# The recurrence's output turned to tokens by features in its own stage, and added by GpSimd in the middle stage

### What is the reference?

```python
xn = _layernorm(x)                       # x: 4 x 2048 x 256, f32
# recurrence
r = sigmoid(xn @ Wa + ba); i = sigmoid(xn @ Wx + bx)
at = sigmoid(Lam) * exp(-r * log(8))
bt = sqrt(1 - at*at) * (i * xn)
y[t] = at[t] * y[t-1] + bt[t]            # an associative scan over the tokens
# attention over 4 of 16 heads that a router picks
x = x + y + attention0(xn) @ Wo + bo
xn = _layernorm(x)
x = x + attention1(xn) + channel_mix(xn) # causal attention, 16 heads; relu(k)**2 gated by sigmoid(r)
```

### Which lines change?

The recurrence gets a PSUM tile `y_ps` with one buffer and an SBUF tile `yt` with two. Two blocks behind, TensorE turns `y` into `y_ps` by eight transposes ahead of its other work of the step, ScalarE copies `y_ps` to `yt` after its other work of the step, and `yt` is stored in tokens by features, to `y0`. In the middle stage the products of `y` with the identity are gone, and GpSimd adds the block of `y0` to `x_bias` in an add of its own, right after its add of `x` and the bias. The queue of the recurrence that issues its transfers is unrolled, as the new helper `straight` does it.

```diff
--- before.py
+++ after.py
@@ -65,6 +65,17 @@
         edge(t)
 
 
+def straight(n, body, ahead, behind):
+
+    def edge(current):
+        def at(d):
+            return Step(0, current + d, n) if 0 <= current + d < n else None
+        body(at)
+
+    for t in range(-ahead, n + behind):
+        edge(t)
+
+
 def wait(e, sem, value):
 
     if isinstance(value, int) and value <= 0:
@@ -132,12 +143,12 @@
             e.wait_ge(shaped, 9)
 
 
-def recurrence(nc, x, Wa, Wx, ba, bx, Lam, xnT, yT, means, ident, passed):
+def recurrence(nc, x, Wa, Wx, ba, bx, Lam, xnT, y0, means, ident, passed):
 
 
 
     x_v = x.rearrange("b (q s p) d -> (b q) p s d", p=P, s=S)
-    yT_v = yT.rearrange("(c p) (t n) -> t p c n", p=P, n=BLOCK)
+    y0_v = y0.rearrange("(t s p) d -> t p s d", p=P, s=S)
     with ExitStack() as ctx:
         sb, pb, sem = names(nc, ctx, "recurrence")
         wa, wx = sb("wa", [P, C, D]), sb("wx", [P, C, D])
@@ -152,9 +163,10 @@
         at_raw, at = sb("at_raw", [P, C, BLOCK]), sb("at", [P, 2, C, BLOCK])
         at_sq, root = sb("at_sq", [P, C, BLOCK]), sb("root", [P, 2, C, BLOCK])
         drive = sb("drive", [P, C, BLOCK])
-        y = sb("y", [P, 2, C, BLOCK])
+        y, yt = sb("y", [P, 2, C, BLOCK]), sb("yt", [P, 2, S, D])
         turn_ps = pb("turn_ps", [P, C, BLOCK])
         gate_ps = pb("gate_ps", [P, 2, C, BLOCK])
+        y_ps = pb("y_ps", [P, S, D])
         block_sum, seq_sum = sb("block_sum", [P, C, QB]), sb("seq_sum", [P, C])
 
         weights_in = sem("weights_in")
@@ -165,13 +177,14 @@
         gates_ready, squashed, decayed = sem("gates_ready"), sem("squashed"), sem("decayed")
         clamped, squared, rooted = sem("clamped"), sem("squared"), sem("rooted")
         driven, scanned, summed = sem("driven"), sem("scanned"), sem("summed")
+        y_turned, yt_ready = sem("y_turned"), sem("yt_ready")
         xt_out, y_out = sem("xt_out", 2), sem("y_out", 2)
         block = ctx.enter_context(nc.Block())
 
         @block.sync
         def _(e):
             def body(at_):
-                load, turned_, prev = at_(3), at_(1), at_(-1)
+                load, turned_, done = at_(3), at_(1), at_(-2)
                 if load is not None:
                     s = load
                     wait(e, normed, (s.t - 1) * S)
@@ -180,16 +193,16 @@
                     s = turned_
                     e.wait_ge(xt_ready, (s.t + 1) * C)
                     e.dma_start(tokens_of(xnT, s.t), xt[:, s.slot]).then_inc(xt_out[s.slot], 16)
-                if prev is not None:
-                    s = prev
-                    e.wait_ge(scanned, (s.t + 1) * C)
-                    e.dma_start(at_step(yT_v, s.t), y[:, s.slot]).then_inc(y_out[s.slot], 16)
+                if done is not None:
+                    s = done
+                    e.wait_ge(yt_ready, s.t + 1)
+                    e.dma_start(at_step(y0_v, s.t), yt[:, s.slot]).then_inc(y_out[s.slot], 16)
 
             for w, v in ((wa, Wa), (wx, Wx)):
                 e.dma_start(w[:], v.rearrange("(c p) h -> p c h", p=P)).then_inc(weights_in, 16)
             for w, v in ((bias_r, ba), (bias_i, bx), (lam, Lam)):
                 e.dma_start(w[:], v.rearrange("(c p) -> p c", p=P), allow_slow_non_contiguous=True).then_inc(weights_in, 16)
-            pipelined(e, NBLK, 4, body, ahead=3)
+            straight(NBLK, body, ahead=3, behind=2)
             for slot in range(2):
                 e.wait_ge(xt_out[slot], 16 * NBLK // 2)
                 e.wait_ge(y_out[slot], 16 * NBLK // 2)
@@ -247,7 +260,7 @@
                     e.tensor_tensor(drive[:], drive[:], root[:, s.slot], ALU.mult).then_inc(driven, 1)
                     e.wait_ge(driven, s.t * 2 + 2)
                     e.wait_ge(clamped, s.t + 1)
-                    wait(e, y_out[s.slot], s.turn * 16)
+                    wait(e, y_turned, s.t - 1)
                     for c in range(C):
                         start = 0.0 if s.q == 0 else y[:, 1 - s.slot, c, BLOCK - 1:BLOCK]
                         e.tensor_tensor_scan(y[:, s.slot, c], at[:, s.slot, c], drive[:, c], start,
@@ -285,7 +298,7 @@
             e.wait_ge(consts, 2)
 
             def body(at_):
-                far, nxt, cur, prev = at_(2), at_(1), at_(0), at_(-1)
+                far, nxt, cur, prev, done = at_(2), at_(1), at_(0), at_(-1), at_(-2)
                 if far is not None:
                     e.wait_ge(stats, (far.t + 1) * 2 * S)
                     wait(e, inverse, far.t)
@@ -324,8 +337,13 @@
                         e.wait_ge(gates_ready, s.t * 2 * C + C + c + 1)
                         e.activation(tanh_i[:, s.slot, c], gate_ps[:, 1, c], ACT.Tanh, bias=bias_i[:, c:c + 1],
                                      scale=0.5).then_inc(squashed, 1)
-
-            pipelined(e, NBLK, 4, body, ahead=2)
+                if done is not None:
+                    s = done
+                    e.wait_ge(y_turned, s.t + 1)
+                    wait(e, y_out[s.slot], s.turn * 16)
+                    e.activation(yt[:, s.slot], y_ps[:], ACT.Copy).then_inc(yt_ready, 1)
+
+            pipelined(e, NBLK, 4, body, ahead=2, behind=2)
 
         @block.gpsimd
         def _(e):
@@ -344,7 +362,15 @@
             e.wait_ge(weights_in, 16 * 5)
 
             def body(at_):
-                nxt, cur = at_(1), at_(0)
+                nxt, cur, done = at_(1), at_(0), at_(-2)
+                if done is not None:
+                    s = done
+                    e.wait_ge(scanned, (s.t + 1) * C)
+                    wait(e, yt_ready, s.t)
+                    for j in range(S):
+                        for c in range(C):
+                            mm = e.transpose(y_ps[:, j, c * P:(c + 1) * P], y[:, s.slot, c, j * P:(j + 1) * P], ident)
+                    mm.then_inc(y_turned, 1)
                 if nxt is not None:
                     s = nxt
                     e.wait_ge(normed, (s.t + 1) * S)
@@ -365,7 +391,7 @@
                                               start=(c == 0), stop=(c == C - 1))
                             mm.then_inc(gates_ready, 1)
 
-            pipelined(e, NBLK, 4, body)
+            pipelined(e, NBLK, 4, body, behind=2)
 
 
 def route(nc, means, Wr, br, chosen, gates):
@@ -957,14 +983,14 @@
             pipelined(e, n_blocks, 2 * QB, body, ahead=2)
 
 
-def between(nc, x, o0, yT, W_o0, b_o0, Wq, Wk, Wv, bq, bk, bv, b_o1, W_r, W_k, W_v, mu_r, mu_k, ident, parts1, v1, base, passed):
+def between(nc, x, o0, y0, W_o0, b_o0, Wq, Wk, Wv, bq, bk, bv, b_o1, W_r, W_k, W_v, mu_r, mu_k, ident, parts1, v1, base, passed):
 
 
 
 
     x_v = x.rearrange("b (q s p) d -> (b q) p s d", p=P, s=S)
     o0_v = o0.rearrange("(t s p) e -> t p s e", p=P, s=S)
-    yT_v = yT.rearrange("(c p) (t n) -> t p c n", p=P, n=BLOCK)
+    y0_v = y0.rearrange("(t s p) d -> t p s d", p=P, s=S)
     parts_v = parts1.rearrange("a r b (o p) (q n) -> b q a r p o n", p=P, n=BLOCK)
     v1_v = v1.rearrange("(b g) p (q s) e -> b q g p s e", b=B, s=S)
     base_v = base.rearrange("(t s p) d -> t p s d", p=P, s=S)
@@ -980,7 +1006,7 @@
         mu, nu = sb("mu", [P, 2, C]), sb("nu", [P, 2, C])
         bo0, bo1, bias_v = sb("bo0", [P, D]), sb("bo1", [P, D]), sb("bias_v", [P, D])
         eps = sb("eps", [P, 1])
-        xin, oin, yin = sb("xin", [P, 2, S, D]), sb("oin", [P, 2, S, D]), sb("yin", [P, 2, C, BLOCK])
+        xin, oin, yin = sb("xin", [P, 2, S, D]), sb("oin", [P, 2, S, D]), sb("yin", [P, 2, S, D])
         ot = sb("ot", [P, C, BLOCK])
         x_bias, x2, x2_bias = sb("x_bias", [P, S, D]), sb("x2", [P, S, D]), sb("x2_bias", [P, 2, S, D])
         st, mv = sb("st", [P, S, 6]), sb("mv", [P, S, 2])
@@ -1035,12 +1061,12 @@
                 nxt, cur = at(2), at(0)
                 if nxt is not None:
                     s = nxt
-                    wait(e, x_biased, s.t - 1)
+                    wait(e, x_biased, s.t * 2 - 3)
                     e.dma_start(xin[:, s.slot], at_step(x_v, s.t)).then_inc(x_in[s.slot], 16)
                     wait(e, o_turned, s.t - 1)
                     e.dma_start(oin[:, s.slot], at_step(o0_v, s.t)).then_inc(o_in[s.slot], 16)
-                    wait(e, x2_summed, s.t - 1)
-                    e.dma_start(yin[:, s.slot], at_step(yT_v, s.t)).then_inc(y_in[s.slot], 16)
+                    wait(e, x_biased, s.t * 2 - 2)
+                    e.dma_start(yin[:, s.slot], at_step(y0_v, s.t)).then_inc(y_in[s.slot], 16)
                 if cur is not None:
                     s = cur
                     for a, (ready, tile) in enumerate(((hi_ready, hi), (lo_ready, lo))):
@@ -1133,15 +1159,10 @@
                 if nxt is not None:
                     s = nxt
                     e.wait_ge(ot_ready, (s.t + 1) * C)
-                    e.wait_ge(y_in[s.slot], (s.turn + 1) * 16)
                     wait(e, x2_ready, s.t)
                     for j in range(S):
                         for c in range(C):
-                            e.matmul(x2_ps[:, j], ot[:, c, j * P:(j + 1) * P], wo[:, c], start=(c == 0), stop=False,
```

(16 more changed lines are left out.)

### What does the profiler show before the change?

One profiled execution on the slowest core, in us unless ns is written; L12 is line 12 of the kernel. 1 busy time (PEld: TensorE's weight loads), 2 busy tenths in 40 slices (PEclk: granted clock), 3 DMA queues, 4 the chain that ended last, 5 costly groups with the idle time before them and its releaser, 6 DMA issues. The chain is left out here.

```text
span 4153.9 us, 78702 instructions
## 1 busy us (share of the span) xinstructions
PE 3756.8 (90%) x24496; PEld 2111.4 (51%) x24496; DVE 2937.8 (71%) x4030; ACT 2251.1 (54%) x4267; POOL 1437.3 (35%) x1842
## 2 busy tenths in 40 slices
PE   7666799999999999699993999999999999999998
PEld 3265355555555555488771444444444444444436
DVE  7744888878788886266665877777777777877731
ACT  6732345545455555334330766666666666766661
POOL 1100477777777777533320111111111111111110
PEclk9888799999999999799995999998899999989978
DMA  4358101101101100256554233333333333322207
GB/s 137 113 193 297 51 10 58 57 9 60 57 9 57 60 9 6 75 183 203 198 176 61 32 47 47 47 46 48 47 48 46 48 48 48 47 28 38 35 6 247
DMA packets 252831, 314.65 MB, mean 76 GB/s; under 512 B 65914, under 2 KB 193018, under 8 KB 240122
## 3 DMA queue, kind: packets, MB, share of 16 engines
q1 hardware_dynamic: 252410, 309.43, 28.9%
HBM read 166.11 MB, written 134.22 MB: 72 GB/s over the span
## 5 line engine op out<-in xcount | busy, mean ns | idle before, releaser
L1626 DVE TENSOR_REDUCE attend_part<-attend_item_ps 128x2 f32<-128x1024 f32 (+3 forms) x1280 | 1300.4, 1060 | 405.7 <-PE attend_item_ps L1498 270.7
L1575 ACT ACTIVATE attend_probs<-attend_score_ps 128x512 f32<-128x512 f32 (+3 forms) x2560 | 1179.2, 540 | 666.8 <-PE attend_score_ps L1526 663.9
L861 POOL TENSOR_TENSOR attend_sum_p<-attend_sum_p,attend_probs 128x512 f32<-128x512 f32 x640 | 886.3, 1412 | 231.8 <-ACT attend_probs L835 225.2
L835 ACT ACTIVATE attend_probs<-attend_score_ps,attend_scale_u 128x512 f32<-128x512 f32 x1024 | 625.1, 684 | 582.2 <-PE attend_score_ps L750 576.3
L1526 PE MATMUL attend_score_ps<-attend_qs,attend_ks 49*128 49x512 f32 (+3 forms) x2560 | 789.8, 469 | 68.8 <-DMA attend_qs<-attend_row 39.0
L1606 POOL TENSOR_SCALAR_AFFINE_SELECT attend_probs<-attend_probs 128x128 f32<-128x128 f32 x1024 | 290.5, 292 | 1591.4 <-ACT attend_probs L1575 1572.3
L884 DVE TENSOR_REDUCE attend_part<-attend_item_ps 128x1 f32<-128x512 f32 x1024 | 657.2, 685 | 122.7 <-PE attend_item_ps L760 117.8
L1498 PE MATMUL attend_item_ps<-attend_ks,attend_qs 48*128 48x512 f32 (+3 forms) x2560 | 621.3, 433 | 98.0 <-DMA attend_v<-v 54.6
L1526 PEld LDWEIGHTS attend_score_ps<-attend_qs,attend_ks 49*128 49x128 f32 x2560 | 346.9, 199 | 664.0 <-ACT attend_probs L1575 486.9
L1539 PE MATMUL attend_pv_ps<-attend_probs,attend_v 128*32 128x512 f32 (+3 forms) x5120 | 655.2, 586 | 3.2 <-ACT attend_probs L1575 2.3
L1498 PEld LDWEIGHTS attend_item_ps<-attend_ks,attend_qs 48*128 48x128 f32 x2560 | 371.2, 204 | 219.8 <-DVE attend_part L1626 122.6
(11 more groups left out here) (204 smaller groups left out, 4202.3 us busy)
## 6 DMA issues: line engine op xcount, KB each, us to landing
attend_v<-v SPq DMA_DIRECT2D x24, 1024.0 KB, 22.9
attend_qs<-parts SPq DMA_DIRECT2D x96, 256.0 KB, 8.9
attend_ks<-parts SPq DMA_DIRECT2D x96, 256.0 KB, 18.7
qk_hi<-project_hi SPq DMA_DIRECT2D x32, 512.0 KB, 4.2
qk_lo<-project_lo SPq DMA_DIRECT2D x32, 512.0 KB, 5.4
parts<-between_hi SPq DMA_DIRECT2D x32, 512.0 KB, 3.4
parts<-between_lo SPq DMA_DIRECT2D x32, 512.0 KB, 4.4
v<-between_vs SPq DMA_DIRECT2D x64, 256.0 KB, 3.0
```

The costliest lines, as they stand in the source:

```text
L835: e.activation(probs[:, x % RING, w], score_ps[:, (x * W + w) % BANKS], ACT.Exp, scale=scale_u[:, s.side, w:w + 1]).then_inc(exp_done, 1)
L861: e.tensor_tensor(sum_p[:, s.slot, w], a, probs[:, x % RING, w], ALU.add).then_inc(added_p, 1)
L1575: e.activation(probs[:, x % RING, off:], score_ps[:, x % BANKS, off:], ACT.Exp, scale=DH1 ** -0.5).then_inc(exp_done, 1)
L1626: last = e.tensor_reduce(part[:, u_ * W:(u_ + 1) * W, j, kc], bank[:, :, 0:width], AX.X, ALU.max)
```

### How fast was the old version?

| what | value |
|---|---|
| time, median of 3 runs | 4147.28 us (4140.88 to 4157.58) |
| profiled execution | 4155.63 us, span 4153.9 us |
| busy: TensorE, VectorE, ScalarE, GpSimd | 90%, 71%, 54%, 35% of the span |
| scans of the recurrence | 38.8 to 190.6 us |
| TensorE's work with the identity and `y` in the middle stage | 1745.0 to 2143.2 us |
| 60 to 80 us, in the recurrence: TensorE, VectorE, ScalarE busy | 17.34, 18.74, 18.24 of 20 us |
| 1900 to 2000 us, in the middle stage: TensorE, VectorE, ScalarE, GpSimd busy | 98.06, 63.55, 40.13, 31.51 of 100 us |
| granted clock of TensorE in these two stretches | 0.97, 1.00 |

### What did the forecast say?

The prediction took the middle stage to run at TensorE's pace with VectorE level, and the recurrence to loop through the copy: +28, +17 and about +3 us, sum +48 us or 4195 us, taken as 4190 us (4160 to 4222 us).

### What happened to the run time?

The kernel now needs 0.76% more time.

The changed kernel is slower: 4176.04 us median of 8 runs (4164.76 to 4188.73) against 4146.95 us median of 8 runs (4136.88 to 4157.58). The ratio is 1.0076 with a 95% interval of 1.0058 to 1.0093, so +24 to +39 us. The profiled execution of the changed kernel has a span of 4187.0 us; it is the slowest of the eight.

The account below looks back on a forecast made before the run.

Parts of the forecast that it names:

- the two causes: Middle stage: GpSimd's second add holds up VectorE, +28 us; recurrence: TensorE's next block waits for ScalarE's copy, +17 us.
- three terms of the sum: The sum of +48 us: middle stage +28 us, recurrence +17 us, one more turn at the end about +3 us.
- 1.9 us a block: Middle stage: GpSimd's second add of 2.4 us falls on VectorE's shares and mixes; 15 blocks, +28 us.
- What TensorE saves turns into waiting for VectorE: Middle stage: identity products, 2.4 us a block, lie ahead of TensorE's wait for VectorE's last split; removal gains nothing.
- +28 us for the stage: Middle stage: VectorE's chain gets longer by 1.9 us in each of 15 blocks through GpSimd's second add.
- the loop through the copy: Recurrence: with one y_ps buffer TensorE's block starts only after ScalarE's copy; 11.5 us against about 10.4 us, +1.1 us a block.
- +17 and +3 forecast: Recurrence: +17 us from +1.1 us in 15 blocks, and about +3 us for one more turn at the end.
- The other side: VectorE not slowed by the second add, copy hidden in ScalarE's idle time: up to 1.9 us a block back; faster 0.07.

### Why the kernel got slower, and by less than forecast

The prediction was 4190 us, +43 us, with a sum of +48 us; measured were 4176.04 us, +29 us (24 to 39). The direction and the two causes were right, and three terms of the sum were off. At the start of the last attention the changed kernel is 34.9 us late in the traces: 15.6 us from the recurrence, 21.5 us from the middle stage less 4.5 us in the way into it, and 2.4 us from the first attention.

**Main cause: GpSimd's second add stops VectorE, which sets the pace of the middle stage.** With the add the stage takes 415.0 us from its first gate (VectorE's first instruction for a block) to its last; with the add left out it takes 384.3 us. VectorE's copy of 128x2 elements in that stretch lasts 2137 ns on average while GpSimd's add runs, and 156 or 157 ns before the change, with the add left out, and with the add made by VectorE. In three blocks of 15 there is a MEMSET instead of the copy, and the first instruction behind it is held up. TensorE's second group of products starts after up to 2.5 us of waiting for VectorE. The prediction charged 1.9 us a block, from how long the first add had held up VectorE's total, and expected the stop at the shares and mixes. VectorE's stop (by how much the copy and the shares grew) is 28.9 us / 15 = 1.93 us, most of it at the tiny copy; the stage's cost is 30.7 us / 15 = 2.05 us.

With the identity products put back beside the add the stage took 413.2 us, 28.9 us more than without either, at a granted clock of 1.00 over the stage. In the changed kernel the clock was 0.98: in four of the blocks, after TensorE had waited 1.92 to 2.54 us for VectorE, it was for some microseconds partly at the lower of its two levels (1.2 GHz; 0.77 and then 0.60 of full speed in one of them), and eight matmuls that took 3.69 us at 1.00 took 5.39 us. After a wait of 2.53 us in another block they took 3.69 us, so the wait's length alone doesn't decide it. The prediction hadn't the clock in it. Made by VectorE itself the add costs as much: the stage took 416.3 us.

What the blocking is, the Trainium skill says in "SBUF — State Buffer", section "Who interferes with whom": VectorE shares one pair of its SBUF ports with GpSimd, and between a VectorE instruction in a two-port mode, or with two SBUF inputs, and a GpSimd instruction that reads SBUF the one that came first keeps the pair until it is through. The traces agree: the gate, which reads one operand from PSUM, kept its 1.22 us beside GpSimd, and the total with two SBUF operands took 1.23 us in the last block, where GpSimd does nothing beside it, and 2.3 to 3.2 us beside GpSimd's first add. The copy has one operand and was held up for up to 2.32 us; in which mode it ran no run here shows.

**"What TensorE saves turns into waiting for VectorE": right in the loop, wrong in the unrolled blocks.** This is the step that failed. TensorE's products with the identity are gone, and the prediction held that it would only wait longer for VectorE instead. It read one block in the loop, where both chains took 14.7 us, and put the saving at nothing for all blocks (TensorE's step is 1.9 us a block shorter, 3.26 instead of 5.16 us from the products with `Wo` to the next group, though the products' busy time was 2.4 us). Without the add the stage takes 384.3 us against 393.5 us before, so the removal of the products is worth 9.2 us, 7.2 us of it in the first five blocks, where the list of instructions isn't yet in the loop: there the pace went from 26.2 to 24.8 us a block, in the loop from 26.8 to 26.4 us. VectorE's chain is shorter in the unrolled blocks, and TensorE's value products hadn't waited for its splits there. In the loop it grew by 0.6 us a block, as its total took 3.2 us instead of 2.58 us beside GpSimd's first add, which now begins later after the gate. The way into the stage got 4.5 us shorter as well (76.3 instead of 80.8 us; 77.4 us with the middle stage's change alone, and 80.8 us again with the products put back). In the changed kernel itself only these 4.5 us came back: with the products put back beside the add the stage took 413.2 us from first to last gate, not more than 415.0 us. The prediction's +28 us for the stage is +21.5 us, and +17 us with its lead-in.

**The recurrence: the loop through the copy is real, but shorter than put, and it bites elsewhere.** The prediction had +1.1 us in each of 15 blocks, from a loop of 11.5 us against a pace of 10.4 us. The trace shows the loop at 10.6 us (turn of `y` at 176.51 and 187.10), since TensorE's turns and gates, one after the other, take 8.8 us and not 9.5 us, and their parts overlap. From the first scan on, the first eleven blocks take 118.3 us together against 116.5 us before, hardly more: the other work holds them to about 10.5 us anyway, as with the turn moved out of the loop they took 116.6 us. The last four blocks have less of that work; they used to come every 7.6 to 10.0 us, 34.2 us in all, and now take 42.7 us at the pace of the loop. With TensorE's turn of `y` moved behind its gate products, the last four took 37.5 us and the projection started 8.7 us earlier than in the changed kernel, which shows the loop. The one more turn, copy and store at the end cost 4.5 us, not 3 us. In sum +15.6 us, against +17 and +3 forecast.

With the changed recurrence alone the kernel took 1.0028 (1.0010 to 1.0047) of the time before, with the changed middle stage alone 1.0016 (0.9997 to 1.0035). In stage times the two parts are 18.0 and 21.5 us late at the start of the last attention, 39.5 us together against the 34.9 us of both at once; in the kernel's ratios they add up to 0.44% against 0.76%. The last attention itself varies by 26 us from trace to trace and the first by 5 us, and whether their means differ between these kernels is left open.

The other side, about 4120 us, needed VectorE to be undisturbed and the copy to be hidden. Even with the second add left out, which gave the stage's 30.7 us back but not the recurrence's 15.6 us, the kernel took 4135.72 us against 4143.72 us of before, which is no clear difference (0.9956 to 1.0007).

### What carries over to other kernels?

Before work is taken from the busiest engine, look at who ends the wait behind it: here TensorE was 98% busy and yet its value products waited 0.27 us for VectorE in the loop's blocks already, so most of what it was spared there became a longer wait. Look at more than one block, too: in the unrolled blocks they didn't wait, and there a good part of the saving came through. Work moved to an idle GpSimd isn't free where VectorE's instructions beside it are held up, however small they are (here a total with two operands from SBUF, and a copy of 128x2 elements); compare the length of the same VectorE instruction with and without GpSimd's beside it. A loop over engines with one buffer costs most where the other work thins out, so read the last blocks as well as one in the middle, and put the instruction that waits for a slow copy at the end of the engine's step.

### What did the runs show of the hardware?

- The same VectorE instructions had 0.26 and 0.38 us of idle time ahead of them in the loop, and none in the unrolled blocks, where the waits are on constants. The cause was not tried.
